# Row numbers by shells of cells, bf16 score sums in three parts, a fourth gather buffer and paired squares in a vision tower on one Trainium2 core

## The chip, the cores and the metric

The kernel runs on one core of a Trainium2 chip. The metric is the device time of one execution in microseconds (us). The core has five engines that run their own programs and meet only at semaphores: TensorE (PE, matrix products; PEld is its weight load), VectorE (DVE), ScalarE (ACT), GpSimd (POOL), which here does nothing but issue gathers, and SyncE (SP), which issues the plain transfers.

## The reference

A vision tower over 64 images of 224x224, 197 tokens of width 64 each (12608 token rows). In order:

```python
h = patches @ W + b                      # 196 patches of 768 values, and a class token
h = h + attn(ln(h))                      # 16 query heads of 64, one k/v head, rope, rmsnorm, window 128
h = h + ffn(ln(h))                       # a shared and 8 routed experts (top 2), gelu, width 256
h = h + linear_attn(ln(h))               # gated, 8 heads of 8
h = h + memory_attn(ln(h))               # product keys, below
```

The last block is the one that matters here. For each token and each of 8 heads it scores 64 keys in each of two halves, takes the 16 best of each half, forms the 256 sums of pairs, takes the 16 best sums, weights them by a softmax, and adds up 16 rows (128 floats: key and value) of a table of 8 x 4096 rows:

```python
scores, idx = top_k(sim, 16)                       # sim: [2, b, n, 8, 64]
index = idx[0][..., :, None] + 64 * idx[1][..., None, :]
score = scores[0][..., :, None] + scores[1][..., None, :]
final, pk = top_k(score.reshape(..., 256), 16)
ind = take_along_axis(index, pk) + head * 4096
k = sum_k softmax(final) * keys_table[ind]         # v likewise
```

Then ordinary causal attention over the tokens of an image follows, with these k and v, and an output projection.

## The kernel before, in words

All values are fp32 unless said. The 12608 token rows are cut into 99 tiles of 128 rows. Work is of four kinds:

- **images** (`pair`): the first three blocks for two images, 48 stages each. In an image, the queries of two heads at a time (`n` = 0 to 7) are multiplied (L552), rotated by DVE (L1181), squared by ACT (L906) and summed over the 64 dimensions by PE with a column of ones (`squares`, L544), four products per `n`, one for each of two heads and two token halves.
- **front** of a tile: PE forms the scores of 16 half-heads (L724), ACT copies them (L987), DVE finds the 16 best of each half (L1346 to L1354), builds for each head the 50 pair sums that can be among the 16 best (L1378; CUTS and NC=50), beside them the 50 table row numbers of the same pairs (the same additions, second half of `pairs`), takes the 16 best (L1385 to L1401, their positions in `placef`), and then reads the row number of each of the 7 x 16 winners by comparing the position with `iota`, multiplying by the 50 row numbers and summing, one instruction of 50 elements for each winner (L1412, 112 for a tile, spread over OH_PIECES=11 pieces). L1416 casts them to `rows_at`, on which POOL waits.
- **gathers** (`head`, L1104): heads 1 to 7 of a tile are fetched from the table by 16 indirect DMAs each, so 112 for a tile and 11088 in all. Head g of tile b goes into one of SLOTS=3 buffers G, and POOL waits until ACT has scaled the head three before it (`scaled`). ACT scales the 16 rows by their weights (`scale`, L1024) and DVE sums them (`total`, L1469).
- **dense** for head 0 of a tile: instead of a gather, all 4096 weights are formed. PE turns the shifted scores (L732) and counts (L737), ACT copies them to `sT` and `rT` (L997, L998), PE spreads them over 128 table rows at a time with the 0/1 matrix `pick` (scores in fp32, L765; counts in bf16, L767), ACT exponentiates (L1004), DVE masks (L1452), PE multiplies with the table rows (L753). 16 steps for a tile.
- **reader** (`reader`): the final attention for two images.

The order is written out by hand. `schedule` interleaves the kinds by ticks: a trip has 3 tiles and 32 ticks for each; in each tick an engine runs one stage of the next image pair, a piece of the front of the next tile, a step of the dense part, a share of the reader, and the heads' gathers, scaling (spread over three ticks, one head behind the gather) and sums. Every engine follows this one order and none can overtake a wait. Trips 0 and 1 have no reader, trips 2 to 30 have all (29 full trips), trips 31 and 32 have no images. Before trip 0 the first image runs alone, then the first front, then the second image. DVE's share of the front counts 32 pieces (FRONT_REST=2 empty ones at the end), and its last row-number piece is the 27th, in tick 27.

## Time and profile before

| | |
|---|---|
| median of 3 runs | 15038.83 us (15028.8 to 15049.7) |
| the profiled execution | 14994.58 us, its trace spans 14992.6 us |
| PE / PE weight load / DVE / ACT / POOL busy | 78% / 66% / 65% / 54% / 71% |
| granted TensorE clock, mean | 0.635 of 2.4 GHz |

Busy means that an instruction of the engine was in progress; for POOL the 0.3 us between two gathers, in which nothing else can run, is not counted. The matrix products are pipelined, so their busy time overlaps the weight loads, and consecutive DVE instructions overlap by some tens of ns. In the chain of work that ended last each piece has only the time that was its own.

### The profile page before, as it was taken

How to read it: one execution, taken by the hardware profiler on the slowest of the kernel's cores; microseconds unless marked ns; L12 is line 12 of the kernel's file. 1: busy time of each engine (PE TensorE's matmuls, PEld its weight loads, DVE VectorE, ACT ScalarE, POOL GpSimd, SP SyncE). 2: the span in 40 equal slices, each digit the busy share in tenths (PEclk: the TensorE clock that was granted, in tenths of full speed). 3: DMA queues.
4: the chain of work that ended last, by engine and by line, in shares of the span. 5: the costliest groups of instructions: out<-in, count | busy, mean ns of one | idle time of the engine just before them, and what ended most of it. 6: DMA issues, size and time to landing. Idle time of an engine off the chain costs nothing.

```text
span 14992.6 us, 258243 instructions
## 1 busy us (share of the span) xinstructions
PE 11727.3 (78%) x63618; PEld 9951.4 (66%) x63618; DVE 9777.2 (65%) x56119; ACT 8048.7 (54%) x24870; POOL 10610.1 (71%) x11093
## 2 busy tenths in 40 slices
PE   6777878788888888788888877888888888888544
PEld 5666666667667667666766766666676666676433
DVE  4766666666666666666666666676666666666652
ACT  2555555555555555555555555555555555555432
POOL 1777777777777777777777777777777777777774
PEclk6666666666666656666666666666666666666555
DMA  1222222222222222222222222222222222222221
GB/s 36 76 74 80 80 73 78 79 74 77 78 78 72 79 75 76 79 77 72 79 78 72 81 79 79 73 77 78 74 78 77 74 80 77 73 78 78 78 74 48
DMA packets 599400, 1122.75 MB, mean 75 GB/s; under 512 B 279137, under 2 KB 284595, under 8 KB 597654
## 3 DMA queue, kind: packets, MB, share of 16 engines
q0 software_dynamic: 354816, 727.37, 18.8%
q1 hardware_dynamic: 242966, 377.42, 8.0%
q8 instruction: 574, 9.40, 0.3%
q14 instruction: 1044, 8.55, 0.2%
HBM read 1042.37 MB, written 63.72 MB: 74 GB/s over the span
## 4 chain that ended last, share of the span: by engine, by line
PE 37%; DVE 26%; ACT 17%; issue 11%; POOL 8%; DMA 0%; SPq 0%; ACTq 0%; DVEq 0%; POOLq 0%
ACT GW L1024 8%; POOL G L1104 8%; DVE kv_sum L1469 4%; DVE sims L1412 3%; PE ps L552 3%; PE ps_a L753 3%; PE ps L544 3%; PE ps L655 3%; DVE ranks L1350 2%; PE ps_d L765 2%; PE ps L646 2%; ACT P_hid L916 2%; PE ps_d L724 2%; PE ps L599 2%; PE ps L626 2%
## 5 line engine op out<-in xcount | busy, mean ns | idle before, releaser
L1104 POOL DMA_INDIRECT G<-in_table,rows_at x11088 | 10609.8, 957 | 4214.4 <-issue 3308.0
L1024 ACT ACTIVATE GW<-G,weight 128x128 f32<-128x128 f32 x11088 | 3647.9, 491 | 573.7 <-DMA G<-in_table,rows_at 394.9
L1412 DVE SCALAR_TENSOR_TENSOR sims<-iota,placef,pairs 128x50 f32<-128x50 f32 x11088 | 2223.3, 266 | 2.0
L1452 DVE SCALAR_TENSOR_TENSOR E<-ps_d,E 128x256 f32<-128x256 f32 x1584 | 666.2, 421 | 2190.5 <-ACT E L1004 2176.7
L753 PE MATMUL ps_a<-T,E 128*128 128x128 f32 x6336 | 1619.9, 402 | 233.6 <-DVE E L1452 229.6
L1469 DVE TENSOR_REDUCE kv_sum<-GW 128x128 f32<-128x2048 f32 x693 | 1577.0, 2276 | 334.4 <-ACT GW L1024 334.4
L753 PEld LDWEIGHTS ps_a<-T,E 128*128 128x128 f32 x6336 | 1306.3, 287 | 480.7 <-issue 470.8
L765 PE MATMUL ps_d<-sT,c_pick 128*128 128x128 f32 x6336 | 1486.1, 381 | 15.5 <-ACT sims L987 15.5
L765 PEld LDWEIGHTS ps_d<-sT,c_pick 128*128 128x128 f32 x6336 | 1325.2, 290 | 62.6 <-issue 62.6
L916 ACT ACTIVATE P_hid<-ps,nb,rq 99x99 f32<-99x99 f32 (+1 forms) x2048 | 948.3, 476 | 711.1 <-DVE nb L1215 702.4
L599 PE MATMUL ps<-v,PT 99*99 99x64 f32 x6144 | 830.8, 292 | 230.3 <-DVE O L1224 228.6
L655 PE MATMUL ps<-xT,c_wqq_w 64*128 64x198 f32 x2304 | 847.1, 515 | 138.0 <-ACT P_hid L949 138.0
L599 PEld LDWEIGHTS ps<-v,PT 99*99 99x99 f32 x6144 | 784.7, 212 | 249.7 <-DVE O L1224 225.5
L1412 DVE DVE_READ_ACCUMULATOR sims<-iota,placef,pairs 128x1 f32 x11088 | 889.6, 80 | 0.0
L521 PE MATMUL ps<-c_ident,xn 99*64 99x99 f32 x384 | 91.6, 338 | 960.2 <-DVE xn L1163 960.2
L646 PEld LDWEIGHTS ps<-c_w,P_hid 128*99 128x99 f32 x4608 | 696.4, 249 | 193.6 <-issue 154.3
L552 PE MATMUL ps<-xT,c_wqq_w 64*128 64x198 f32 x2048 | 819.7, 555 | 0.0
L544 PEld LDWEIGHTS ps<-ones,qsq_OT 64*99 64x99 f32 x4096 | 686.6, 268 | 180.8 <-ACT qsq_OT L906 112.5
L575 PE MATMUL ps<-kT,qr_late 128*99 128x99 f32 (+1 forms) x4096 | 799.8, 340 | 0.0
L646 PE MATMUL ps<-c_w,P_hid 128*99 128x64 f32 x4608 | 779.4, 341 | 19.5 <-ACT P_hid L949 19.5
L544 PE MATMUL ps<-ones,qsq_OT 64*99 64x1 f32 x4096 | 719.5, 295 | 66.6 <-ACT qsq_OT L906 64.4
L891 ACT ACTIVATE logs<-mv,eps_ln 99x2 f32<-99x2 f32 x320 | 94.5, 295 | 1239.1 <-DVE mv L1157 1236.5
(219 smaller groups left out, 22657.1 us busy)
## 6 DMA issues: line engine op xcount, KB each, us to landing
T<-dense_rows SPq DMA_DIRECT2D x792, 256.0 KB
G<-in_table,rows_at POOLq DMA_INDIRECT x11088
kv_rows<-kv_sum SPq DMA_DIRECT2D x99, 512.0 KB
r_kv<-kv_rows SPq DMA_DIRECT2D x64, 792.0 KB
pix<-in_pixT SPq DMA_DIRECT2D x66, 594.0 KB, 4.4
xb<-xn_rows SPq DMA_DIRECT2D x99, 32.0 KB
r_h<-h_rows SPq DMA_DIRECT2D x64, 49.5 KB
r_x<-xn_rows SPq DMA_DIRECT2D x64, 49.5 KB
```

Of the source, the lines that this page charges most:

```text
L544: mm = nc.tensor.matmul(ps[0][0:TT, QSS + t * HQ + hh:QSS + t * HQ + hh + 1], qsq[:, hh % (HQ // 2), tok(t)], ones[:], start=True, stop=True)
L552: mm = nc.tensor.matmul(ps[2 + n % 2][:, a * NP:(a + 1) * NP], wqq[:, 2 * n + a, :], xT, start=True, stop=True)
L599: mm = nc.tensor.matmul(o, PT[n % 2][:, col:col + TT], v[:, s, :], start=(s == 0), stop=(s == t))
L646: mm = nc.tensor.matmul(out, hid[:, e % KEEP, f, tok(t)], k["w2"][:, e, f, :], start=(f == 0), stop=(f == 1))
L655: mm = nc.tensor.matmul(ps[2 + e % 2][:, f * NP:(f + 1) * NP], w1[:, e, f * 128:(f + 1) * 128], xT_moe, start=True, stop=True)
L753: mm = nc.tensor.matmul(ps_a[:, h * 2 * D:(h + 1) * 2 * D], E[(n - 2) % 3][:, a * TILE:(a + 1) * TILE], T[at2 // GROUP % RING][:, at2 % GR ...
L765: mm = nc.tensor.matmul(bank[:, a * TILE:(a + 1) * TILE], pick[:, (at + a) * TILE:(at + a + 1) * TILE], sT[:, h * TILE:(h + 1) * TILE], st ...
L916: e = nc.scalar.activation(P[:, n % KEEP, a * w:(a + 1) * w], ps[2 + n % 2][0:TT, a * w:(a + 1) * w], ACT.Exp, scale=rq[:, t, hh:hh + 1], ...
L1024: ins = nc.scalar.activation(scaled_rows[:, :, j], rows[:, j * 2 * D:(j + 1) * 2 * D], ACT.Copy, scale=weight[b][:, g, j:j + 1])
L1104: pool.indirect_dma_start(G[(b * NG + g) % SLOTS][:, j * 128:(j + 1) * 128], None, c["table"], bass.IndirectOffsetOnAxis(ap=rows_at[b][:, ...
L1412: own.step(nc.vector.scalar_tensor_tensor(out=onehot[:, hh % HG, kk, :], in0=iota[:], scalar=placef[:, hh, kk:kk + 1], in1=pairs[:, 1, ND ...
L1469: added = nc.vector.tensor_reduce(kv_sum[:, :, hh, :], scaled_rows.rearrange("p (a d) k -> p a d k", a=2), AX.X, ALU.add)
```

## The change

1. **Shells.** The pair of ranks r and c can be among the 4 best only if (r+1)(c+1) is at most 4 (8 cells), among the 8 best only if at most 8 (20 cells). A second list of row numbers, `pair_rows`, is built for the 7 gathered heads in the order of these shells, with `cell_no` (made at setup) naming the original position of each. Winners 1 to 4 and 5 to 8 of all heads are read with three wide instructions each (compare, multiply, sum: 7 x 4 x 8 and 7 x 4 x 20 elements). The other 56 keep one instruction each. `pairs` loses its second half: the additions are made for 8 groups instead of 16 (7 instructions), and 14 more build `pair_rows`. OH_PIECES is 7, FRONT_REST 5.
2. **Three bf16 parts.** DVE splits the shifted scores into three bf16 parts (4 instructions, each after the one before), PE turns them by 3 bf16 products, ACT copies these and the counts in one instruction to `sr`, and a dense step has 3 bf16 products for each half in place of one fp32 product. `pick` is bf16.
3. **A fourth gather buffer.** SLOTS=4. The 21 heads of a trip use the buffers in the order SLOT; heads 3 to 14 wait for the head four before them, the others for three before, as until now.
4. **Squares for two heads.** ACT squares the two heads of a pair into the two halves of the partitions (2 instructions of 198 elements for one of 396), and PE sums both with one product of 128 rows and 2 columns for each token half: 2 products for 4.
5. Setup has 31 more small DVE instructions.

```diff
+SHELLS = (((0, 1, 0, 4), (1, 1, 0, 2), (2, 2, 0, 1)),
+          ((0, 1, 4, 4), (1, 1, 2, 2), (2, 2, 1, 1), (4, 4, 0, 1)),
+          ((0, 1, 8, 8), (1, 1, 4, 4), (2, 1, 2, 3), (3, 1, 2, 2), (4, 1, 1, 2), (5, 3, 1, 1), (8, 8, 0, 1)))
+NEAR = (8, 20, NC)
-FRONT_STEPS = 256
-FRONT_REST = 2
+FRONT_STEPS = 224
+FRONT_REST = 5
-SLOTS = 3
+SLOTS = 4
+SLOT = ((0, 1, 2, 3) * 3 + (0, 1, 2) * 3)
+BACK = ((3,) * 3 + (4,) * 12 + (3,) * 6)
-OH_PIECES = 11
+OH_PIECES = 7
...
-                            for hh in (2 * n, 2 * n + 1):
-                                for t in range(2):
-                                    mm = nc.tensor.matmul(ps[0][0:TT, QSS + t * HQ + hh:QSS + t * HQ + hh + 1], qsq[:, hh % (HQ // 2), tok(t)], ones[:], start=True, stop=True)
+                            for t in range(2):
+                                mm = nc.tensor.matmul(ps[0][0:TT, QSS + t * HQ + 2 * n:QSS + t * HQ + 2 * n + 2], qsq[:, n, tok(t)], ones[:], start=True, stop=True)
...
-                    for h in range(ND):
-                        mm = nc.tensor.transpose(ps_d[1][:, h * TILE:(h + 1) * TILE], shifted_sim[:, h].rearrange("p a k -> p (a k)"), k["ident"][:])
+                    for j in range(3):
+                        mm = nc.tensor.matmul(ps_d[1][:, j * TILE:(j + 1) * TILE], thirds[:, j, :], ident_b[:], start=True, stop=True)
...
-                                mm = nc.tensor.matmul(bank[:, a * TILE:(a + 1) * TILE], pick[:, (at + a) * TILE:(at + a + 1) * TILE], sT[:, h * TILE:(h + 1) * TILE], start=True, stop=True)
-                            for a in range(2):
-                                mm = nc.tensor.matmul(bank[:, (2 + a) * TILE:(3 + a) * TILE], pick_b[:, (at + a) * TILE:(at + a + 1) * TILE], rT[:, h * TILE:(h + 1) * TILE], start=True, stop=True)
+                                chunk = pick[:, (at + a) * TILE:(at + a + 1) * TILE]
+                                for j in range(3):
+                                    nc.tensor.matmul(bank[:, a * TILE:(a + 1) * TILE], chunk, sr[:, (2 - j) * TILE:(3 - j) * TILE], start=(j == 0), stop=(j == 2))
+                                mm = nc.tensor.matmul(bank[:, (2 + a) * TILE:(3 + a) * TILE], chunk, sr[:, 3 * TILE:4 * TILE], start=True, stop=True)
...
-                            nc.scalar.activation(qsq[:, 2 * n % (HQ // 2):2 * n % (HQ // 2) + 2, :].rearrange("p a t -> p (a t)"), ps[2 + n % 2][0:D, 0:2 * NP], ACT.Square).then_inc(S["q_sq"], 1)
+                            nc.scalar.activation(qsq[0:D, n, :], ps[2 + n % 2][0:D, 0:NP], ACT.Square)
+                            nc.scalar.activation(qsq[D:2 * D, n, :], ps[2 + n % 2][D:2 * D, NP:2 * NP], ACT.Square).then_inc(S["q_sq"], 1)
...
-                    nc.scalar.activation(sT[:], ps_d[1][:, 0:ND * TILE], ACT.Copy).then_inc(sT_ready, 1)
-                    nc.scalar.activation(rT[:], ps_d[1][:, ND * TILE:2 * ND * TILE], ACT.Copy).then_inc(rT_ready, 1)
+                    nc.scalar.activation(sr[:], ps_d[1][:], ACT.Copy).then_inc(rT_ready, 1)
...
-                    wait_apart(pool, scaled, t * NG + g + 1, met)
+                    wait_apart(pool, scaled, t * NG + g + 1 + SLOTS - BACK[b * NG + g], met)
...
+                    own.link(nc.vector.tensor_copy(thirds[:, 0, :], whole))
+                    own.link(nc.vector.tensor_tensor(rest[:], whole, thirds[:, 0, :], ALU.subtract))
+                    own.link(nc.vector.tensor_copy(thirds[:, 1, :], rest[:]))
+                    nc.vector.tensor_tensor(thirds[:, 2, :], rest[:], thirds[:, 1, :], ALU.subtract).then_inc(stage_ready, 1)
...
+                    for shell in SHELLS:
+                        for r0, rn, c0, n in shell:
+                            own.step(nc.vector.tensor_tensor(pair_rows[:, :, at:at + rn * n].rearrange("p g (r n) -> p g r n", r=rn),
+                                                             half[0][:, 1, ND:HV, r0:r0 + rn].unsqueeze(3).to_broadcast([TILE, NG, rn, n]),
+                                                             half[1][:, 1, ND:HV, c0:c0 + n].unsqueeze(2).to_broadcast([TILE, NG, rn, n]), ALU.add))
+                            at += rn * n
...
+                    for q in range(2):
+                        n, ks = NEAR[q], slice(4 * q, 4 * q + 4)
+                        shape = [TILE, NG, 4, n]
+                        one = near[q]
+                        own.step(nc.vector.tensor_tensor(one, cell_no[:, 0:n].unsqueeze(1).unsqueeze(1).to_broadcast(shape), placef[:, :, ks].unsqueeze(3).to_broadcast(shape), ALU.is_equal))
+                        own.wait()
+                        own.step(nc.vector.tensor_tensor(one, one, pair_rows[:, :, 0:n].unsqueeze(2).to_broadcast(shape), ALU.mult))
+                        own.wait()
+                        own.step(nc.vector.tensor_reduce(rowf[:, :, ks], one, AX.X, ALU.add))
+                    yield
...
-                        for j in range(piece * NG * TOPK // OH_PIECES, (piece + 1) * NG * TOPK // OH_PIECES):
-                            hh, kk = divmod(j, TOPK)
-                            own.step(nc.vector.scalar_tensor_tensor(out=onehot[:, hh % HG, kk, :], in0=iota[:], scalar=placef[:, hh, kk:kk + 1], in1=pairs[:, 1, ND + hh, :],
-                                                                    op0=ALU.is_equal, op1=ALU.mult, accum_out=rowf[:, hh, kk:kk + 1]))
+                        for j in range(piece * NG * 8 // OH_PIECES, (piece + 1) * NG * 8 // OH_PIECES):
+                            hh, kk = divmod(j, 8)
+                            own.step(nc.vector.scalar_tensor_tensor(out=onehot[:, hh % HG, kk, :], in0=cell_no[:], scalar=placef[:, hh, 8 + kk:9 + kk], in1=pair_rows[:, hh, :],
+                                                                    op0=ALU.is_equal, op1=ALU.mult, accum_out=rowf[:, hh, 8 + kk:9 + kk]))
```

## Rows read from the trace of the kernel before

**Rows 1.** First part of the profile's page: busy time of the engines.

```profile
span 14992.6 us, 258243 instructions
PE 11727.3 (78%) x63618; PEld 9951.4 (66%) x63618; DVE 9777.2 (65%) x56119; ACT 8048.7 (54%) x24870; POOL 10610.1 (71%) x11093
```

**Rows 2.** Busy time by stretches: start:end, length, engines (x instructions), granted clock, DMA.

```profile
503.00:946.00 443.00, 329.06 (x1745) 285.33 (x1745) 303.32 (x1780) 235.98 (x717) 336.61 (x350) 0.61 0.27 75
2275.00:13350.00 11075.00, 9021.15 (x49297) 7664.65 (x49297) 7476.63 (x42803) 6208.90 (x19139) 8045.83 (x8411) 0.64 0.28 77
8477.00:8920.00 443.00, 356.20 (x2003) 302.71 (x2001) 307.73 (x1767) 252.68 (x780) 329.34 (x345) 0.66 0.29 80
9363.00:9806.00 443.00, 362.73 (x1949) 307.16 (x1948) 293.03 (x1662) 244.22 (x752) 316.29 (x332) 0.63 0.27 75
14236.00:14679.00 443.00, 206.27 (x937) 164.46 (x936) 234.34 (x1473) 153.73 (x523) 336.01 (x352) 0.53 0.27 76
```

**Rows 3.** Waits of POOL, whole span: who waited for whom, us, times, longest.

```profile
POOL G L1104 <- ACT GW L1024: 487.3, 212, 91.6
POOL G L1104 <- DVE rows_at L1416: 419.1, 67, 219.6
```

**Rows 4.** The same view, first 503 us.

```profile
POOL G L1104 <- ACT GW L1024: 94.3, 4, 91.6
```

**Rows 5.** First and last gather (of 11088) in the order of time: start, length, idle before.

```profile
220.48 1.09 POOL L1104 DMA_INDIRECT G<-in_table,rows_at  x1 [219.58 <-DVE rows_at L1416]
...
14824.09 0.94 POOL L1104 DMA_INDIRECT G<-in_table,rows_at  x1 [0.30 <-issue]
```

**Rows 6.** Chain that ended last, ten full trips (5000 to 9433 us), shares by line.

```profile
by line: issue 9.8%; ACT GW L1024 9.1%; DVE sims L1412 4.3%; DVE kv_sum L1469 4.2%; PE ps_a L753 3.7%; PE ps L552 3.6%; PE ps L544 3.3%; PE ps L655 3.3%; DVE ranks L1350 2.8%; PE ps_d L765 2.6%; PE ps L646 2.5%; ACT P_hid L916 2.2%; PE ps_d
```

**Rows 7.** Single pieces of that chain: start, own time, work.

```profile
70.86 2.75 PE ps L544 x16
...
205.31 2.02 DVE sims L1412 x20
...
7040.10 0.85 PE ps_d L765 x4
7040.95 0.21 PE ps_d L767 x2
...
7065.60 1.72 PE ps_d L737 x16
```

**Rows 8.** Groups of DVE instructions by form: busy us, mean ns of one, idle before.

```profile
L1378 DVE TENSOR_TENSOR pairs<-half 128x256 f32<-128x256 f32 x99 | 41.0, 415 | 0.0
L1440 DVE TENSOR_REDUCE ssum<-ex 128x8 f32<-128x128 f32 x99 | 27.7, 280 | 2.8
L1357 DVE CAST half<-ranks 128x128 f32<-128x128 uint32 x99 | 22.7, 230 | 0.0
L1378 DVE TENSOR_TENSOR pairs<-half 128x48 f32<-128x48 f32 x99 | 19.8, 200 | 0.0
```

**Rows 9.** Groups of ACT instructions by form, same columns.

```profile
L906 ACT ACTIVATE qsq_OT<-ps 64x396 f32<-64x396 f32 x512 | 253.9, 496 | 857.8 <-DVE qr_late L1181 857.8
L1052 ACT ACTIVATE r_P<-ps_r,r_nb 99x198 f32<-99x198 f32 x512 | 212.9, 421 | 567.9 <-DVE r_nb L1494 567.0
L987 ACT ACTIVATE sims<-ps_d 128x512 f32<-128x512 f32 x198 | 110.7, 598 | 24.4 <-PE ps_d L724 23.5
L997 ACT ACTIVATE sT<-ps_d 128x128 f32<-128x128 f32 x99 | 30.0, 303 | 126.6 <-PE ps_d L737 104.9 <-issue 21.7
L998 ACT ACTIVATE rT<-ps_d 128x128 bf16<-128x128 f32 x99 | 28.0, 282 | 0.0
```

**Rows 10.** Order of time near 7048 us: a DVE instruction and the gather beside it.

```profile
7047.93 1.20 DVE L1433 TENSOR_TENSOR sims<-keys_k,idx_at 128x2048 bf16<-128x2048 bf16 x1
...
7048.05 1.88 POOL L1104 DMA_INDIRECT G<-in_table,rows_at  x1 [0.30 <-issue]
```

**Rows 11.** A wait of ACT in trips 0 and 1 (503 to 1389 us).

```profile
ACT GW L1024 <- DMA G<-in_table,rows_at: 73.3, 16, 9.1
```

More of the change, by code:

```diff
@@ L1122, in _ @@
                 dve.wait_ge(consts_in, CONSTS)
-                nc.vector.memset(ones[:], 1.0).then_inc(setup, 1)
+                for a in range(2):
+                    for c2 in range(2):
+                        nc.vector.memset(ones[a * D:(a + 1) * D, c2:c2 + 1], float(a == c2)).then_inc(setup, 1)
                 for t in range(2):
@@ L1127, in _ @@
                 nc.vector.tensor_copy(ident_b[:], k["ident"][:]).then_inc(setup, 1)
+                at = 0
+                for shell in SHELLS:
+                    for r0, rn, c0, n in shell:
+                        for r in range(r0, r0 + rn):
+                            first = sum(CUTS[0:r]) + c0
+                            nc.vector.tensor_copy(cell_no[:, at:at + n], iota[:, first:first + n]).then_inc(setup, 1)
+                            at += n
                 nc.vector.tensor_copy(keys_k[:, 0:NC, :], iota[:].unsqueeze(2).to_broadcast([TILE, NC, TOPK])).then_inc(setup, 1)
@@ L1376, in front @@
                         rn = CUTS.count(n)
-                        out = pr[:, :, at:at + rn * n].rearrange("p g (r n) -> p g r n", r=rn)
-                        own.step(nc.vector.tensor_tensor(out, f0[:, :, r0:r0 + rn].unsqueeze(3).to_broadcast([TILE, R, rn, n]),
-                                                         f1[:, :, 0:n].unsqueeze(2).to_broadcast([TILE, R, rn, n]), ALU.add))
+                        own.step(nc.vector.tensor_tensor(pairs[:, :, at:at + rn * n].rearrange("p g (r n) -> p g r n", r=rn),
+                                                         half[0][:, 0, :, r0:r0 + rn].unsqueeze(3).to_broadcast([TILE, HV, rn, n]),
+                                                         half[1][:, 0, :, 0:n].unsqueeze(2).to_broadcast([TILE, HV, rn, n]), ALU.add))
                         at += rn * n
                         r0 += rn
+                    at = 0
+                    for shell in SHELLS:
+                        for r0, rn, c0, n in shell:
+                            own.step(nc.vector.tensor_tensor(pair_rows[:, :, at:at + rn * n].rearrange("p g (r n) -> p g r n", r=rn),
+                                                             half[0][:, 1, ND:HV, r0:r0 + rn].unsqueeze(3).to_broadcast([TILE, NG, rn, n]),
+                                                             half[1][:, 1, ND:HV, c0:c0 + n].unsqueeze(2).to_broadcast([TILE, NG, rn, n]), ALU.add))
+                            at += rn * n
                     yield
@@ L1384, in front @@
                     for hh in range(HV):
-                        own.step(nc.vector.max(best[:, hh, 0:8], pairs[:, 0, hh, :]))
+                        own.step(nc.vector.max(best[:, hh, 0:8], pairs[:, hh, :]))
                     yield
@@ L1388, in front @@
                     for hh in range(ND, HV):
-                        own.step(nc.vector.max_index(place[:, hh - ND, 0:8], best[:, hh, 0:8], pairs[:, 0, hh, :]))
+                        own.step(nc.vector.max_index(place[:, hh - ND, 0:8], best[:, hh, 0:8], pairs[:, hh, :]))
                     yield
                     for hh in range(HV):
-                        own.step(nc.vector.match_replace(pairs2[:, hh, :], best[:, hh, 0:8], pairs[:, 0, hh, :], LOWEST))
+                        own.step(nc.vector.match_replace(pairs2[:, hh, :], best[:, hh, 0:8], pairs[:, hh, :], LOWEST))
                     yield
```

46 lines of the change are left out of this document (22 added, 24 removed).

## The prediction

> **What bounds the kernel now.** I read the busy times first [rows 1]: no engine is full, though POOL is nearer to it than its 71% says, because each gather is followed by 0.30 us in which nothing else runs [rows 5]. Gathers without the waits: from the first start to the last end are 14825.0 - 220.5 = 14604.5 us [rows 5]; less 487.3 + 419.1 - 219.6 = 686.8 us of waits [rows 3], that is 13917.8 us for 11088, or 1.255 us each. Then the stretches. Over 25 full trips 8411 gathers took 11075 us, so a trip of 336 takes 442.4 us [rows 2], while its gathers need 336 x 1.255 = 421.8. A full trip is therefore not bound by POOL; some 21 us of each are POOL waiting. Trips 0 and 1, which have no reader, and the last trips, which have no images, run at 350 to 352 gathers in 443 us [rows 2], the pace of the gathers, and there it is ACT that waits for rows of the table [rows 11].
>
> What sets the 442.4 us is told by the chain [rows 6]: it goes from engine to engine, no line has 10% of it, POOL has none, and PE, DVE and ACT work for each other in an order that none can change. Such a chain shortens by the part of the saved work that lies on it. The span, taken apart along POOL, is 220.5 before the first gather, 686.8 of waits, 13917.8 of gathers and 167.6 after the last one, together 14992.7. The waits are what a faster rest can take away. 94.3 of them are at the start [rows 4], the other 592 in the 29 full trips.
>
> **The change part by part**, first for a full trip of three tiles.
>
> *Row numbers.* Removed: 56 of 112 single instructions in a tile, at 2.02 / 10 = 0.20 us each (20 pieces are ten instructions with their accumulator reads) [rows 7], 11.2 us. Added: for an fp32 instruction with two SBUF tensors 48 elements take 200 ns and 256 take 415 [rows 8], so 150 ns and 1.03 ns for an element. 224 elements: 381 ns, 560: 729. The sums go by 280 ns at 128 elements [rows 8] and the same slope: 379 and 725. Together 2 x 381 + 379 + 2 x 729 + 725 = 3.3 us, and 3.4 with the waits between them, since each needs the one before. Pair sums: 7 instructions lose 400 elements, 0.4 us; 14 new ones with 350 elements are 2.5 us by their durations. Neighbours overlap, so the net is between 1.0 and 2.1; I take 1.5, because short instructions overlap most. Three parts: two casts at 230 and two subtractions of 128 elements at 282 [rows 8], 1.0, with the waits 1.1. DVE has thus 11.2 - 3.4 - 1.5 - 1.1 = 5.2 us less in a tile (4.5 to 6), 15.6 in a trip. The single instructions are 4.3% of 442.4 = 19.0 us of the chain [rows 6], of 3 x 112 x 0.20 = 67.2 that they take: 28%. At that share the chain loses 4.4 us.
>
> *Squares.* 16 records of L544 took 2.75 us [rows 7], so a pair of heads 1.38; half goes, 0.69 x 16 = 11 us in a trip. A product of 128 rows has not been seen with one or two columns, but L544 has 99 columns of weights to load whatever the rows, so I take half, and for the bound a quarter. The chain has 3.3% = 14.6 us of it [rows 6]: 7.3 less. ACT now needs two instructions of 198 elements for one of 396. A 198 element one costs 421 at L1052, or, on the line between 303 at 128 and 496 at 396, 354 [rows 9]: 16 times 212 to 346 ns, 3.4 to 5.5 us in a trip. ACT's share on the chain, by L1024 with 9.1% = 40 us of 336 x 0.49 = 165, is 24%: 1 us more.
>
> *Score sums.* A dense step took 0.85 for the fp32 pairs and 0.21 for the bf16 pair, 1.06 us [rows 7]. It will be eight bf16 products at 1.72 / 16 = 0.107 us [rows 7], 0.86: 19% less, 9.6 us in a trip. On the chain are 2.6% for L765 and in proportion 0.6% for L767, 14.3 us: 2.7 less. The three turns instead of one fp32 turn are 0.2 us in a tile, between the tiles, and hidden. One ACT copy of 512 elements at 598 replaces 303 + 282 [rows 9], no change; PE waited for both before, so its wait is the same. If the fp32 weights had been loaded under other products, the gain would be zero at the least.
>
> *The fourth buffer and the earlier row numbers.* `rows_at` comes in tick 24 instead of 27, some 14 us earlier, and 12 of 21 heads may be gathered one head sooner. Both shorten waits of POOL, and POOL is not on the chain of a full trip, so they bring nothing there. They pay at the ends. Before the second image is through, POOL has filled its buffers and waits 91.6 us [rows 4]; now it gathers 16 more rows first, 16 x 1.25 = 20 us. When the last full trip ends POOL can be up to one head further; I count half of that, 10 us.
>
> *New waits.* DVE waits inside the three parts and inside the six wide instructions. Behind them are only its own pieces of the tick (image, dense mask, sums), and the bubbles are in the prices. `stage_ready` comes a microsecond later, for a PE step at the first tick of the next tile, some twenty ticks away. SP and its queue are passed by nothing.
>
> *The start.* The first front is 5.2 us shorter, the first image 8 x 0.69 = 5.5; 31 small setup instructions cost about 3: the first gather is at 213. The second image is 5.5 shorter, the fourth buffer gives 20. In all 33 us, and trips 0 and 1, at the pace of the gathers, carry it on.
>
> **The sum.** The old chain, with the new prices, is 4.4 + 7.3 + 2.7 - 1 = 13.4 us shorter: 429.0. Another chain can be the longest then, never a shorter one: I give 2 us back for it. TensorE's granted clock was 0.64 in full trips with PE busy for 81% and 0.53 in the last ones with 47% [rows 2]; PE will be busy for 79%, so the clock falls by about a hundredth. The stretch at 0.66 had 345 gathers and that at 0.63 had 332 [rows 2], 3.8% for three hundredths or 5.6 us for one, as an upper end, since a gather more or less comes from elsewhere too; the lower end is 0, and I take 1.4. A full trip gets 10 us shorter, 432.4, still 10 above the gathers. 29 x 10 + 33 + 10 = 333: the span becomes 14660. The median of the runs lies 15038.8 - 14994.6 = 44 above the profiled execution: **14700 us**.
>
> The gathers themselves get a little slower. One took 1.88 us instead of 0.94 beside a DVE instruction of 1.20 us with two SBUF inputs [rows 10]. Over all, POOL's mean is 10610.1 / 11093 = 0.956 [rows 1], 0.016 above 0.94 or 1.6 us in a tile, against at least 2.4 (L1433 and its twin) + 1.9 (L1378) us of such instructions: a share of at most 0.37. The four wide ones add 2.2 us in a tile, so 0.8 of gather (0 to 1.7). With 10 us of room in a full trip that costs nothing. The Trainium skill (SBUF — State Buffer, "Who interferes with whom") says that a DVE instruction with two SBUF inputs contends with GpSimd instructions that read SBUF, and that casts in a two-port mode shut GpSimd out for their whole length. By that rule at its full length the four wide instructions cost 2.2 us of gather in a tile and the two new casts 0.5 more, 267 in all, which speaks against the change where the gathers bind: the first rival below would be 14680 instead of 14490. The row, with 0.94 lost for 1.20, is near the rule; the mean shows far less, and the single instructions that go have two SBUF inputs as well.
>
> **The rivals.**
>
> *The gathers take over (0.17).* If the work saved counts in full or more, the rest falls under the gathers: for it speaks that POOL is within 5% of full, and that the reader's removal alone was enough in trips 0 and 1. Then 213 + (94.3 - 20 - 5.5) + 13918 + 99 x 0.8 + 168 = 14447, with the 44 14490, and some waits left: **14500**. Against it: the old chain needs 429.0 at least.
>
> *The chain moves aside (0.18).* DVE's and PE's pieces interleave, and what was just behind L1412 and L544 (L1469, L1024, L753 [rows 6]) may end last at once. With 4 of 13.4 us kept: 29 x 4 + 43 = 159, **14880**. If nothing at all is kept, only the 33 to 43 us of the ends, it is 15000 (0.06); that is also the case in which the change does not do what it says, such as a product of 128 rows that costs as much as two.
>
> *The clock falls (0.09), slower.* PE gets lighter and its steps shorter. If the granted clock falls from 0.64 to 0.60, at 5.6 us a hundredth a trip gains 22 us and loses 11.4: 29 x 11 - 43 = 276 more, **15310**. It decides from 2.3 hundredths on: (11.4 + 43 / 29) / 5.6. Against it: with PE busy for 47% the clock was still 0.53, and in trip 0, with 74%, 0.61 [rows 2]. The Trainium skill (TensorE: Matmul & The Clock Gate, "Part 1: The HAM clock gate") has the throttled half rate as the default, released by activity of PE; by it every product taken away works against the clock, and the stretches of rows 2 agree in direction.
>
> **How the numbers follow.** Forecast 0.50, the gathers 0.17, the chain aside 0.18, nothing kept 0.06, the clock 0.09. The range leaves out the last two and the far edges: low 14480 is the gathers' case, high 14900 the one with a third kept. The unknown prices (squares at a quarter: +3.6 us of chain, clock 0 to 5.6, ACT, pair sums) move the forecast by 29 x 4 = 120 each way, inside it. A measurement tells about 0.2%, 30 us. Faster by more: 0.50 + 0.17 + 0.18 = 0.85, and 0.02 of the 0.06, since the ends alone bring 33 to 43 us: 0.87. Within: the other 0.04. Slower: 0.09.
>
> **What would show it.** The first gather at 213 us, and 48 to 64 gathers before the next wait of about 69. L1412 at 5544 instructions of about 0.27 us, the wide ones at 0.38 and 0.73. L544 with 2048 records, 0.69 us for four in a row; eight bf16 products in 0.86. Full trips of 432 us, with POOL's waits down from 592 to about 300 (wrong if they are under 100: the gathers bind, or above 450: the chain moved). ACT waits for rows in full trips would show the gathers' rival, a granted clock under 0.62 the slower one. The chain should show L544 at half, L1412 near 2.5%.

## The result, and the profile after

The changed kernel takes 14831.3 us (median; 14817.5 to 14837.9) against 15038.7: a ratio of 0.9862, interval 0.9847 to 0.9877. It is 207 us faster where 339 were forecast, inside the range of 14480 to 14900. The profiled executions span 14836.1 and 14992.6, so the traces have 156 us of it to show, against 333 in the forecast's sum.

Busy time of the engines, first part of the page of the changed kernel, answering to [rows 1]:

```profile
span 14836.1 us, 252831 instructions
PE 11361.4 (77%) x64936; PEld 9591.2 (65%) x64936; DVE 9237.2 (62%) x47438; ACT 8207.2 (55%) x25283; POOL 10688.9 (72%) x11093
```

The waits of POOL over the whole span, answering to [rows 3]:

```profile
POOL G L1110 <- ACT GW L1030: 412.4, 112, 68.0
POOL G L1110 <- DVE rows_at L1450: 221.0, 14, 213.3
```

Its first and last gather, answering to [rows 5]:

```profile
214.20 1.09 POOL L1110 DMA_INDIRECT G<-in_table,rows_at  x1 [213.30 <-DVE rows_at L1450]
...
14667.22 0.94 POOL L1110 DMA_INDIRECT G<-in_table,rows_at  x1 [0.30 <-issue]
```

Trip 0 and the 25 full trips, the view of [rows 2] (start:end, length, busy time of PE, PEld, DVE, ACT, POOL, clock, DMA):

```profile
503.00:946.00 443.00, 329.23 (x1847) 281.88 (x1848) 299.08 (x1596) 249.75 (x756) 336.94 (x349) 0.60 0.28 78
2275.00:13350.00 11075.00, 8841.33 (x50858) 7483.72 (x50857) 7130.26 (x36505) 6411.38 (x19711) 8191.47 (x8498) 0.63 0.28 77
```

Taken apart along POOL as in the prediction: 214.2 before the first gather, 412.4 + 221.0 - 213.3 = 420.1 of waits (68.0 of them at the start), 167.9 after the last gather's end at 14668.2, and so 14668.2 - 214.2 - 420.1 = 14033.9 of gathers, 1.266 us each. The start came as forecast (213, and a wait of 69, after 64 gathers). A full trip is 11075 x 336 / 8498 = 437.9 us, 4.5 shorter and not 10, and 352 us of waits are left in the full trips, where about 300 were forecast. The waits for the row numbers, some 7 us a trip before, are nearly gone; those for ACT went from 487.3 - 94.3 = 393 us to 412.4 - 68.0 = 344.

The gathers as taken apart here are 116 us longer in all, 1.17 us a tile. This sum holds two things, as the lines of the two pages and of the waits show, before and after:

```profile
L1104 POOL DMA_INDIRECT G<-in_table,rows_at x11088 | 10609.8, 957 | 4214.4 <-issue 3308.0
POOL G L1104 <- issue: 3308.0, 10809, 0.7
```

```profile
L1110 POOL DMA_INDIRECT G<-in_table,rows_at x11088 | 10688.6, 964 | 3978.7 <-issue 3345.3
POOL G L1110 <- issue: 3345.3, 10962, 0.7
```

The durations grew by 79 us, 0.80 us a tile, just what was reckoned (0.8, bounds 0 to 1.7). The other 37 us are pauses between gathers: 153 more of them are counted as pauses, because there are 153 fewer waits in which they would be hidden.

The single prices held, ACT's squares a little under theirs (332 ns for 354 to 421). DVE's groups by form (the wide instructions, and the single ones at half their number), and ACT's two squares:

```profile
L1446 DVE SCALAR_TENSOR_TENSOR sims<-cell_no,placef,pair_rows 128x50 f32<-128x50 f32 x5544 | 1120.4, 266 | 1.7
L1438 DVE TENSOR_TENSOR sims<-sims,pair_rows 128x560 f32<-128x560 f32 x99 | 73.9, 747 | 3.4
L1436 DVE TENSOR_TENSOR sims<-cell_no,placef 128x224 f32<-128x224 f32 x99 | 37.6, 380 | 0.0
```

```profile
L912 ACT ACTIVATE qsq_OT<-ps 64x198 f32<-64x198 f32 x512 | 170.3, 333 | 759.7 <-DVE qr_late L1196 755.6
L913 ACT ACTIVATE qsq_OT<-ps 64x198 f32<-64x198 f32 x512 | 169.8, 332 | 6.0
```

A dense step is eight bf16 products from 7004.09 to 7004.92, 0.83 us (PE in the order of time: start, length):

```profile
7004.09 0.50 PE L772 MATMUL ps_d<-sr,c_pick 128*128 128x128 bf16 x3
7004.39 0.31 PE L773 MATMUL ps_d<-sr,c_pick 128*128 128x128 bf16 x1
7004.49 0.52 PE L772 MATMUL ps_d<-sr,c_pick 128*128 128x128 bf16 x3
7004.81 0.31 PE L773 MATMUL ps_d<-sr,c_pick 128*128 128x128 bf16 x1
```

So the instructions cost what was reckoned and the trip gained less than half. What did not stay is the clock: 0.619 over the span, from 0.635, where a hundredth was allowed for. Products that were not touched became slower with it, as the second layer of the experts, whose mean was 341 ns in the kernel before, shows (some of it comes without a change of load: in E6 below, with PE's work as before, the mean is 351):

```profile
L654 PE MATMUL ps<-c_w,P_hid 128*99 128x64 f32 x4608 | 821.4, 354 | 26.8 <-ACT P_hid L956 26.8
```

The profile follows the chain that ended last back only a short way in the changed kernel, so the shares that the prediction named for L1412 and L544 on it can't be compared.

### The profile page after: what moved, and what is told of

Its sections match the earlier page's. It is cut to its first block and busy times, and to the rows that moved or that the text cites. A ratio compares the mean times of both kernels' runs of the same rounds, so it can differ in the third digit from the quotient of the medians.

```text
span 14836.1 us, 252831 instructions
## 1 busy us (share of the span) xinstructions
PE 11361.4 (77%) x64936; PEld 9591.2 (65%) x64936; DVE 9237.2 (62%) x47438; ACT 8207.2 (55%) x25283; POOL 10688.9 (72%) x11093
## 5 line engine op out<-in xcount | busy, mean ns | idle before, releaser
L1110 POOL DMA_INDIRECT G<-in_table,rows_at x11088 | 10688.6, 964 | 3978.7 <-issue 3345.3
L772 PE MATMUL ps_d<-sr,c_pick 128*128 128x128 bf16 x9504 | 1322.1, 286 | 15.4 <-ACT sims L994 15.4
L772 PEld LDWEIGHTS ps_d<-sr,c_pick 128*128 128x128 bf16 x9504 | 1066.1, 135 | 129.7 <-issue 62.5
L1446 DVE SCALAR_TENSOR_TENSOR sims<-cell_no,placef,pair_rows 128x50 f32<-128x50 f32 x5544 | 1120.4, 266 | 1.7
L607 PE MATMUL ps<-v,PT 99*99 99x64 f32 x6144 | 866.3, 301 | 225.8 <-DVE O L1239 221.1
L663 PE MATMUL ps<-xT,c_wqq_w 64*128 64x198 f32 x2304 | 884.4, 534 | 112.3 <-ACT P_hid L956 112.3
L773 PE MATMUL ps_d<-sr,c_pick 128*128 128x128 bf16 x3168 | 903.8, 285 | 0.0
L654 PEld LDWEIGHTS ps<-c_w,P_hid 128*99 128x99 f32 x4608 | 735.0, 261 | 213.7 <-issue 167.7
L654 PE MATMUL ps<-c_w,P_hid 128*99 128x64 f32 x4608 | 821.4, 354 | 26.8 <-ACT P_hid L956 26.8
L560 PE MATMUL ps<-xT,c_wqq_w 64*128 64x198 f32 x2048 | 836.8, 564 | 0.0
L663 PEld LDWEIGHTS ps<-xT,c_wqq_w 64*128 64x128 f32 x2304 | 616.0, 298 | 203.4 <-ACT P_hid L956 153.3
L1361 DVE MAX8 half<-sims 128x8 f32<-128x64 f32 x3168 | 419.2, 209 | 516.8 <-ACT sims L994 516.7
```

Source lines behind the costliest of these rows:

```text
L560: mm = nc.tensor.matmul(ps[2 + n % 2][:, a * NP:(a + 1) * NP], wqq[:, 2 * n + a, :], xT, start=True, stop=True)
L607: mm = nc.tensor.matmul(o, PT[n % 2][:, col:col + TT], v[:, s, :], start=(s == 0), stop=(s == t))
L654: mm = nc.tensor.matmul(out, hid[:, e % KEEP, f, tok(t)], k["w2"][:, e, f, :], start=(f == 0), stop=(f == 1))
L663: mm = nc.tensor.matmul(ps[2 + e % 2][:, f * NP:(f + 1) * NP], w1[:, e, f * 128:(f + 1) * 128], xT_moe, start=True, stop=True)
L772: nc.tensor.matmul(bank[:, a * TILE:(a + 1) * TILE], chunk, sr[:, (2 - j) * TILE:(3 - j) * TILE], start=(j == 0), stop=(j == 2))
L773: mm = nc.tensor.matmul(bank[:, (2 + a) * TILE:(3 + a) * TILE], chunk, sr[:, 3 * TILE:4 * TILE], start=True, stop=True)
```

## The experiments

Each was timed against the kernel before on the same chip; the medians of before were 15037.5 (E1 to E4), 15027.8 (E5 to E8), 15038.7 (E9 to E11) and 15040.2 (E12), its granted clock 0.628 to 0.638. The ratios on record do not come exactly out of these medians (E1: 0.9898 by the medians, 0.9888 on record), so a gain is given both ways where it matters. Two theories and a smaller one stood against each other: A, the granted clock falls with PE's load and takes the gain; B, the chain moves aside whatever is saved; C, ACT's doubled squares eat the paired products.

### E1 to E4: one part at a time

The edits are the parts of the change by themselves: E1 has part 1, E2 part 2, E3 part 4 on the kernel before; E4 is the changed kernel with

```diff
-SLOTS = 4
-SLOT = ((0, 1, 2, 3) * 3 + (0, 1, 2) * 3)
-BACK = ((3,) * 3 + (4,) * 12 + (3,) * 6)
+SLOTS = 3
+SLOT = (0, 1, 2) * 7
+BACK = (3,) * 21
```

> The kernel before with the shells alone (part 1: wide instructions for winners 1 to 8, the separate list of row numbers, 7 pieces, 5 empty ones). DVE has 11.2 - 3.4 - 1.5 = 6.3 us less in a tile. The account of the prediction (28% of DVE's saving lies on the chain) gives 3 x 6.3 x 0.28 = 5.3 us for a full trip: 15039 - 29 x 5.3 - 3 = 14880. Theory A (the saving on the other engines was lost because TensorE's granted clock fell from 0.635 to 0.619 in the changed kernel) expects all of it here, 14880, with the clock at 0.635, since PE's work is the same. Theory B (the chain moves aside whichever engine is relieved) expects half, 14960.

> The kernel before with the bf16 score sums in three parts alone (part 2). The account of the prediction: 2.7 us less for PE on the chain, 0.9 more for DVE's four instructions, 1.8 us for a full trip: 14987. Theory A (clock) expects nothing or a loss, 15040 to 15060, with a lower granted clock (0.625), because PE's lighter steps cost it clock. Theory B expects 15010.

> The kernel before with the paired squares alone (part 4). The account of the prediction: 7.3 us less for PE, 1 more for ACT in a full trip, and 11 at the start: 15039 - 29 x 6.3 - 11 = 14845. Theory C (ACT's two instructions take 0.67 us where one took 0.50, and PE now waits for them: L552 waits 248 us for ACT where its forerunner L544 waited 64) expects 14980 or more, with that wait near 250 us in this kernel too. Theory A also expects little (14980), but with the granted clock at 0.625 or below and no new wait of PE for ACT.

> The changed kernel with three gather buffers instead of four (part 3 undone). The prediction has the fourth buffer worth 20 us at the start, up to 20 at the end of the full trips and nothing in them: 14831 + 30 = 14860, full trips unchanged at 438 us. The rival, that the buffer also shortens the full trips, expects more than 14890.

| | median us | ratio (interval) | clock |
|---|---|---|---|
| E1, shells alone | 14884.0 | 0.9888 (0.9867 to 0.9908) | 0.640 |
| E2, bf16 sums alone | 15028.0 | 0.9994 (0.9981 to 1.0007) | 0.617 |
| E3, paired squares alone | 14930.5 | 0.9918 (0.9897 to 0.9938) | 0.630 |
| E4, changed, three buffers | 14837.3 | 0.9856 (0.9836 to 0.9876) | 0.620 |

The shells gave 153 us (168 by the ratio), all that the account had for them (14880); B, with half, falls for this part. The bf16 sums gave nothing that can be told from no change, and of the single parts they alone have a clock well under that of before. With them PE is busy 8985.50 x 336 / 8388 = 359.9 us in a full trip, against 9021.15 x 336 / 8411 = 360.4 before, although by the prediction's prices 9.6 us of its work are gone:

```profile
2275.00:13350.00 11075.00, 8985.50 (x51706) 7595.04 (x51706) 7532.22 (x42925) 6214.77 (x19021) 8036.68 (x8388) 0.62 0.28 76
```

For E2 theory A had asked for 15040 to 15060 at 0.625. The squares gave 107 of 194 (123 by the ratio), between the account's 14845 and the 14980 of A and C. The buffer is worth 6 us by the medians and nothing by the ratios (0.9856 without, 0.9862 with), less than these runs tell apart. In its stretch it did what was forecast: the first long wait is 68.0 us with it and 87.4 without, as the two views of E4 show:

```profile
POOL G L1110 <- ACT GW L1030: 442.6, 229, 87.4
POOL G L1110 <- issue: 3314.7, 10858, 0.7
```

The 20 us are not in the end time. In sum it saves 22 us of POOL's waits after the first gather, and 31 us of pauses are counted in their place (3345.3 against 3314.7, 104 more of them); a full trip takes 437.9 us with it and 437.3 without.

Shells and squares alone add up to 260 us (0.0112 + 0.0082 = 0.0194 by the ratios). With the sums and the buffer added, the changed kernel has 207 (0.0138). So something in it costs the others.

### E5: the changed kernel without the bf16 sums

Part 2 undone, three buffers (the fp32 `pick`, 16 KB in each partition, takes the place of the fourth):

```diff
-        pick = sb("c_pick", [2 * NK, CHUNKS * TILE], BF16)
+        pick = sb("c_pick", [2 * NK, CHUNKS * TILE])
...
-                                for j in range(3):
-                                    nc.tensor.matmul(bank[:, a * TILE:(a + 1) * TILE], chunk, sr[:, (2 - j) * TILE:(3 - j) * TILE], start=(j == 0), stop=(j == 2))
+                                mm = nc.tensor.matmul(bank[:, a * TILE:(a + 1) * TILE], pick[:, (at + a) * TILE:(at + a + 1) * TILE], sT[:, h * TILE:(h + 1) * TILE], start=True, stop=True)
```

> The changed kernel without the bf16 sums (part 2 undone, so the fp32 sums of before) and with three buffers, since the fp32 matrix takes the fourth one's place. Alone, the shells brought 153 us, the squares 107, the bf16 sums 10 with the granted clock down from 0.635 to 0.617, and the fourth buffer 6. Theory A (the bf16 sums cost clock and so take back from the others) expects the two to add up: 15038 - 153 - 107 = 14778, clock near 0.635. Theory B (what is saved on two engines overlaps, whichever parts they are) expects the time of the changed kernel with three buffers, 14837 to 14850.

Measured: 14736.1 us, ratio 0.9807 (0.9789 to 0.9824), clock 0.640. That is 292 us under its before. By the ratios it is just the sum of the two parts (0.0193 against 0.0194), so they add up, as A had it, and B, which asked for 14837 to 14850, falls. The ratio with the sums is 0.9856 (E4). The bf16 sums cost the changed kernel about 0.5% (the ratios differ by 0.0049, some 75 us; by their intervals 35 to 115). The full trips of E5, in the view of [rows 2], are 11075 x 336 / 8580 = 433.7 us:

```profile
2275.00:13350.00 11075.00, 8877.70 (x48652) 7537.16 (x48650) 7134.26 (x36564) 6448.95 (x19948) 8265.97 (x8580) 0.65 0.28 78
```

PE is busy 347.7 us in such a trip, and 349.2 in one of E4, which has the lighter steps:

```profile
2275.00:13350.00 11075.00, 8842.83 (x50933) 7484.72 (x50931) 7145.29 (x36567) 6413.08 (x19732) 8213.81 (x8509) 0.63 0.28 77
```

### E6 and E7: the two sides of the paired squares

E6 splits ACT's instruction only; E7 halves PE's products only, and gives the second head of each pair the sum of the first.

```diff
-                            nc.scalar.activation(qsq[:, 2 * n % (HQ // 2):2 * n % (HQ // 2) + 2, :].rearrange("p a t -> p (a t)"), ps[2 + n % 2][0:D, 0:2 * NP], ACT.Square).then_inc(S["q_sq"], 1)
+                            nc.scalar.activation(qsq[:, 2 * n % (HQ // 2), :], ps[2 + n % 2][0:D, 0:NP], ACT.Square)
+                            nc.scalar.activation(qsq[:, 2 * n % (HQ // 2) + 1, :], ps[2 + n % 2][0:D, NP:2 * NP], ACT.Square).then_inc(S["q_sq"], 1)
```

```diff
-                            for hh in (2 * n, 2 * n + 1):
-                                for t in range(2):
-                                    mm = nc.tensor.matmul(ps[0][0:TT, QSS + t * HQ + hh:QSS + t * HQ + hh + 1], qsq[:, hh % (HQ // 2), tok(t)], ones[:], start=True, stop=True)
+                            for t in range(2):
+                                mm = nc.tensor.matmul(ps[0][0:TT, QSS + t * HQ + 2 * n:QSS + t * HQ + 2 * n + 2], qsq[:, 2 * n % (HQ // 2), tok(t)], ones[:], start=True, stop=True)
```

> The kernel before, with ACT's squares in two instructions of 198 elements instead of one of 396, and PE's four products as before. Measured in the changed kernel these are 332 + 333 ns for 496, 0.17 us more for each of 16 in a full trip, 2.7 us of ACT. The prediction's account (24% on the chain) gives 0.7 us for a full trip: 15038 + 20 = 15058. Theory C (ACT's second instruction lies in the path PE - DVE - ACT - PE of this stage in full length) expects 2.7 x 29 = 78 more, 15115.

> The kernel before, with ACT's one instruction as before and two products of 64 rows and 2 columns for each pair of heads instead of four (the sum of the second head of each pair is left out: it gets that of the first, so the output changes). The prediction's account: 7.3 us for a full trip and 11 at the start: 15038 - 223 = 14815. Theory C expects this, about 80 us below the 14930 of the paired squares with ACT's two instructions, and no new wait of PE for ACT. Theory A (clock) expects 14930 here too, with a clock of 0.63, since PE's load is that of the paired squares.

E6: 15040.6 us, ratio 1.0014 (1.0002 to 1.0026), as the account had it and not C's 78 us. E7: 14891.4 us, 0.9908 (0.9885 to 0.9931), clock 0.627. Halving the products is worth 136 us, not 223; ACT's side takes 13 of it by E6 (21 by the ratio). Theory C falls, although PE does wait more for ACT there: before, in the changed kernel, in E3 and in E7.

```profile
PE ps L544 <- ACT qsq_OT L906: 64.4, 94, 5.2
```

```profile
PE ps L552 <- ACT qsq_OT L913: 248.3, 160, 9.4
```

```profile
PE ps L543 <- ACT qsq_OT L906: 177.8, 162, 7.3
```

```profile
PE ps L543 <- ACT qsq_OT L905: 151.8, 122, 9.4
```

E7 has ACT's one instruction as before and the wait rose all the same, so it is not ACT's second instruction that makes it. It took the place of work that is gone: with its products halved PE arrives earlier at a path from DVE's rotation through ACT's square that is hardly shorter. That PE bounded the stage before is a reading of these waits.

### E8: the bf16 sums without DVE's split

```diff
-                    own.link(nc.vector.tensor_copy(thirds[:, 0, :], whole))
-                    own.link(nc.vector.tensor_tensor(rest[:], whole, thirds[:, 0, :], ALU.subtract))
-                    own.link(nc.vector.tensor_copy(thirds[:, 1, :], rest[:]))
-                    nc.vector.tensor_tensor(thirds[:, 2, :], rest[:], thirds[:, 1, :], ALU.subtract).then_inc(stage_ready, 1)
+                    nc.vector.tensor_copy(thirds[:, 0, :], whole).then_inc(stage_ready, 1)
```

One cast is left of the four instructions, and all three products take the same part, so the scores lack the two small parts.

> The kernel before, with PE's and ACT's side of the bf16 sums (eight bf16 products a step) but without DVE's split: one cast instead of four instructions, and all three products take the same part, so the scores are wrong by the two small parts. It takes away 0.84 us of DVE in a tile from the run with the bf16 sums alone (15028, clock 0.617). Theory A (their PE saving is eaten by the lower clock) expects 15010 to 15028 and a clock of 0.617 again. The rival, that DVE's four instructions in the middle of the front eat it, expects the prediction's 2.7 us for a full trip: 15038 - 78 = 14960 or less.

Measured: 15048.3 us, ratio 1.0013 (1.0004 to 1.0023), clock 0.610. That is 20 us over A's window and far over the rival's 14960. Without the split they bring even less. DVE's four instructions are not what eats them. Why the clock fell by 0.007 more, with the products the same in number and form, is open.

### E9 to E11: load that does nothing

If the clock follows PE's load, useless load should pay. E9 makes the six score products of a step twice in the changed kernel; E10 and E11 put one and four products of 128x512 ahead of each step of E5.

```diff
-                                for j in range(3):
-                                    nc.tensor.matmul(bank[:, a * TILE:(a + 1) * TILE], chunk, sr[:, (2 - j) * TILE:(3 - j) * TILE], start=(j == 0), stop=(j == 2))
+                                for _ in range(2):
+                                    for j in range(3):
+                                        nc.tensor.matmul(bank[:, a * TILE:(a + 1) * TILE], chunk, sr[:, (2 - j) * TILE:(3 - j) * TILE], start=(j == 0), stop=(j == 2))
```

```diff
+                            for _ in range(1):
+                                nc.tensor.matmul(bank[:], ident_b[:], keys_k[:, 0:32, :].rearrange("p k r -> p (k r)"), start=True, stop=True)
                             for a in range(2):
```

> The changed kernel, in which each dense step makes its six bf16 score products twice (the second time over the first, so nothing changes in the values): 14 products a step for 8. That is 6 x 0.107 = 0.64 us more of PE for each of 48 steps, 31 us in a full trip at 1.2 GHz. If PE's work only costs time, at the share of these steps that lies on the chain (19% to 40%) a full trip gets 6 to 12 us longer: 14831 + 170 to 350 = 15000 to 15180, the granted clock as it was (0.62). Theory A (the clock follows PE's work, and the fp32 sums had kept it up) expects the clock back at 0.64 or more and a time within 60 us of 14831.

> The run without the bf16 sums (14736, clock 0.640), with one product of 128 rows and 512 columns in bf16 ahead of each dense step, into the bank that the step then overwrites: pure load, 0.43 us at 1.2 GHz, 0.21 at 2.4, 10 to 20 us in a full trip. Work that only costs time: 4 to 8 us for a full trip at PE's 40% of the chain, 14850 to 14970. Theory A: the clock rises to 0.66 or more and gives it back, 14736 within 50.

> The same with four such products ahead of each dense step, 41 to 82 us of PE in a full trip. Work that only costs time: 16 to 33 us for a full trip, 15200 to 15700. Theory A: the clock rises clearly (0.75 or more), so that the other PE work takes up to a third less, and the time lies under 15000; if the clock rises and the time still grows by more than 260 us, the load costs more than the clock gives.

| | median us | ratio (interval) | clock |
|---|---|---|---|
| E9, changed, score products twice | 14701.3 | 0.9779 (0.9758 to 0.9800) | 0.679 |
| E10, E5 and one filler a step | 14653.7 | 0.9749 (0.9728 to 0.9769) | 0.683 |
| E11, E5 and four fillers a step | 14717.2 | 0.9792 (0.9771 to 0.9813) | 0.753 |

More work made the kernel faster, twice. E9 does everything that the changed kernel does and 9504 products more, and takes 130 us less. E10 is 82 us faster than E5 and the fastest version here, 2.5% under before and 1.2% under the changed kernel. With four fillers the clock rises on to 0.753, but their own time takes back most of it. All three left the account by which work only costs time far behind; E9 and E10 also lie under A's own windows (130 us for 60, 82 for 50), and E11 is as A had it. The same group of products as above, untouched in E9, went from 354 ns to

```profile
L654 PE MATMUL ps<-c_w,P_hid 128*99 128x64 f32 x4608 | 757.7, 333 | 18.8 <-ACT P_hid L957 18.6
```

and the full trips of E10 are 11075 x 336 / 8653 = 430.0 us:

```profile
2275.00:13350.00 11075.00, 8757.36 (x49813) 7449.63 (x50378) 7189.53 (x36810) 6504.30 (x20145) 8339.35 (x8653) 0.69 0.28 79
```

PE's busy time is lower than in E5 although its work is larger. The Trainium skill (TensorE: Matmul & The Clock Gate, "Part 1: The HAM clock gate") has the half rate as the default that activity releases. The runs agree in direction: products added moved the granted clock up (0.619 to 0.679, 0.640 to 0.683 to 0.753), products taken away moved it down, clearly for the sums (E2) and by little for the squares (E3 and E7, 0.626 to 0.633 beside 0.628 to 0.638 of before). No run delays PE by the time of a filler without work, so it is not shown how much of the gain is the clock and how much the moved order in time.

### E12: the filler in the changed kernel

The same filler as in E10, one a step, in the changed kernel with all its parts.

> The changed kernel, bf16 sums and four buffers included, with the one filler product of 512 columns ahead of each dense step (0.43 us at 1.2 GHz). The bf16 sums brought nothing on top of before and cost 95 us on top of the other parts (14831 against 14736), with the clock down by 0.02. If that is the clock alone, a filler that holds the clock at 0.67 or more lets their saving through: 14654 - 78 = 14580, down to where the gathers bind (14500). If the bf16 sums cost time in another way too (their DVE instructions, their place), this kernel stays above the filler run with fp32 sums, 14660 to 14750, at a clock near 0.67.

Measured: 14835.5 us, ratio 0.9872 (0.9849 to 0.9894), clock 0.660. Both expectations missed it: 14580 if the clock were all, and 14660 to 14750 if not. The clock is back above that of before, the group L654 is down from 354 to 336 ns, and nothing was gained over the 14831.3, though E9's doubled products had brought this same kernel 130 us, at 0.679. So the mean clock alone does not carry the explanation, and the bf16 sums cost 182 us against E10. Perhaps it matters where the clock is granted. The attention stage of both images of one trip (from the instruction that writes `kT` to the one that adds the output projection to `h`, by DVE's starts), the view of [rows 2], of the changed kernel,

```profile
5123.00:5206.80 83.80, 66.55 (x487) 59.71 (x487) 51.84 (x259) 51.27 (x182) 63.69 (x67) 0.79 0.25 69
5352.90:5429.60 76.70, 63.26 (x428) 57.13 (x428) 46.92 (x227) 47.79 (x171) 55.37 (x59) 0.71 0.25 69
```

of E9

```profile
5084.90:5164.90 80.00, 65.79 (x561) 59.32 (x561) 51.60 (x259) 51.09 (x183) 60.79 (x64) 0.85 0.25 69
5311.10:5382.10 71.00, 57.72 (x458) 51.98 (x458) 46.81 (x227) 47.52 (x171) 53.66 (x57) 0.83 0.26 73
```

and of E12:

```profile
5121.20:5203.40 82.20, 67.42 (x499) 58.55 (x499) 52.10 (x258) 51.43 (x182) 62.48 (x65) 0.80 0.26 69
5348.80:5426.60 77.80, 63.38 (x433) 54.44 (x433) 46.81 (x228) 47.57 (x171) 56.42 (x60) 0.76 0.25 69
```

160.5, 151.0 and 160.0 us. The means of the 25 full trips between 2275 and 13350 us, cut at the same instructions, say the same less strongly (us in a trip, and granted clock):

| stage | before | changed | E5 | E9 | E10 | E12 |
|---|---|---|---|---|---|---|
| start of image to kT (squares) | 91.9, 0.53 | 87.6, 0.53 | 87.4, 0.54 | 89.1, 0.60 | 88.5, 0.59 | 88.3, 0.58 |
| attention | 158.9, 0.78 | 160.4, 0.75 | 158.9, 0.76 | 157.3, 0.79 | 155.1, 0.81 | 159.9, 0.77 |
| to the experts' router | 22.0, 0.61 | 19.5, 0.63 | 19.6, 0.73 | 19.3, 0.87 | 19.2, 0.81 | 19.6, 0.75 |
| experts | 114.9, 0.59 | 116.4, 0.56 | 114.7, 0.59 | 114.6, 0.61 | 114.6, 0.61 | 115.4, 0.59 |
| linear attention | 54.9, 0.54 | 53.9, 0.55 | 53.5, 0.58 | 53.0, 0.63 | 53.0, 0.64 | 54.6, 0.65 |

Most of what the fillers gave is in the attention stage: 3.1 us from the changed kernel to E9 and 3.8 from E5 to E10, and 1.8 more in E9's experts; the squares' stage got 1.1 to 1.5 longer. In E12 the clock rose most where the stage did not follow (linear attention: 0.65 and 54.6 us) and by 0.02 in the attention stage, which lost 0.5 us. The bf16 sums show in the experts: 116.4 at 0.56 for 114.7 at 0.59 in E5, with less work beside them. This is a reading of traces, not an experiment, and differences of 2 us need care: E6, with PE's work and time as before, has 116.8 in the experts and 157.1 in attention. Why the same filler lifts the clock of the attention stage by 0.05 beside fp32 sums and by 0.02 beside bf16 sums is open, and so is how much of the 182 us is not clock at all.

## Why the prediction was right, and what in it was mis-sized

**The bound.** Right: the full trips are bound by a chain through three engines, not by the gathers (437.9 us for 336 x 1.266 = 425), and shells and squares, which touch no gather, each moved them. The ends came as reckoned (first gather 214.2 for 213, first wait 68.0 for 69, 167.9 after the last one).

**Row numbers.** Right, in its prices, and the rule that 28% of DVE's saving counts gave the time: 153 us in E1 (168 by the ratio), where the account has 29 x 5.3 + 3 = 157. The two profiled executions have less of it: a full trip of 438.4 us for 442.4, 4.0 for 5.3.

**Squares.** The mechanism is right, the size is not: 107 us for 194. Both steps of it are measured apart, 136 for the forecast 223 on PE and 13 for the forecast 20 on ACT. The term that was too large is the 7.3 us a trip, half of L544's 14.6 on the chain: when half of L544 is gone, PE waits for the path over DVE and ACT (64 us in all before, 152 in E7). The stage lost 3.2 us of a trip in E3 (91.9 to 88.7) with PE's products some 10 us shorter, and the experts got 2.8 longer (117.7, at 0.57 of the clock), so that a full trip of the trace is 440.0 us for 442.4. The bound with a quarter, 3.6 us a trip, was nearer.

**Score sums.** The step that failed most. Their 1.8 us a trip (2.7 on PE less DVE's share) were forecast as 52 us of gain; alone they brought 10, within the noise, and beside the other parts they cost some 75. The price of a step was right (0.83 for 0.86); what they do to the clock was not in the price of the part. The clock stood in the sum as one hundredth and 1.4 us a trip; it fell by 1.6 over the span, and E2 and E5 put nearly all of that (0.635 to 0.617, 0.640 to 0.620) on the sums, not on the squares. That the sums cost time in company is measured; that they cost it by the clock is what E9 and E10 speak for and E12 leaves open.

**The slower rival.** Its sign, a granted clock under 0.62, came (0.619), and the kernel is faster all the same: by its own price it needed 2.3 hundredths to decide and got 1.6. It was right in direction, and priced for the change as a whole, where one part made it.

**The fourth buffer.** 30 us forecast, 6 measured (none by the ratios), although the wait that it was to shorten is 20 us shorter.

**The gathers.** Their durations grew by 0.80 us a tile, as forecast, but not for the reason given, so part of this is luck. (By its own numbers the prediction's 1.6 us is 0.016 x 112 = 1.8.) Give the excess over 0.94 us of every gather of 1.0 us or more to the DVE group that overlaps it longest. Then 61 us of 216 stand beside the 14 short additions (L1401, 61 gathers, the longest of 2.90 us), 25 beside the wide instructions, and 110 beside the pair L1467 and L1471, which had 41 of 130 in the kernel before, where the short additions of L1378 had 29. The forecast counted only the four wide ones. Here one gather took 2.31 us beside the last of 7 and all of 14 short additions:

```profile
7027.75 2.31 POOL L1110 DMA_INDIRECT G<-in_table,rows_at  x1 [0.30 <-issue]
```

and DVE by starts in the same stretch:

```profile
7026.94 0.97 DVE L1393 TENSOR_TENSOR pairs<-half 128x128 f32<-128x128 f32 x7
7027.83 1.40 DVE L1401 TENSOR_TENSOR pair_rows<-half 128x28 f32<-128x28 f32 x14
```

The Trainium skill's rule (SBUF — State Buffer, "Who interferes with whom"), that a DVE instruction with two SBUF inputs contends with a GpSimd instruction that reads SBUF, agrees with this row; at its full length for the wide ones and the casts it asks for 2.7 us a tile, an estimate of the prediction, which the mean does not show.

**The sum.** With E1's 153, E3's 107, the buffer's 6 and the sums' loss of some 75 in company one has 191, measured 207; by the ratios 0.0112 + 0.0082 - 0.0049 = 0.0145, measured 0.0138. The largest misses are the squares (some 90 us too high) and the sums (some 125); the 3.4 us a trip that the forecast gave back for another chain and for the clock, 99 us in all, cover about half of them.

## What to carry to other kernels

Take a change of several parts apart before keeping it: here the version without one part is 0.6% faster than the whole. Where TensorE stands at half its clock most of the time, lighter products are not a gain by themselves; read the granted clock and the mean of an untouched group of products beside the time, and try a product that does nothing: here it paid in E9 and E10 and not in E12. Of a saving on an engine that is only the last of several in a stage, count what the next path leaves.

## What was not expected of the hardware

- Useless products made the kernel faster: 9504 of them by 130 us (14831.3 to 14701.3, clock 0.619 to 0.679), 1584 of 128x512 by 82 us (14736.1 to 14653.7, clock 0.640 to 0.683). With four times as many the clock is 0.753 and the time 14717.2.
- bf16 products in place of fp32 ones of the same shape went with 0.02 less granted clock in each of three settings: 0.635 to 0.617, 0.640 to 0.620, 0.683 to 0.660.
- The same filler that gave E10 82 us gave the changed kernel nothing (14835.5), with the clock up from 0.619 to 0.660.
- A gather beside a row of short DVE additions took 2.31 us for 0.94, and such rows stand beside more of the gathers' excess (61 us) than the wide instructions do (25).
- With 9.6 us of PE's work taken out of a full trip (an estimate from the price of a step), PE was busy for as long as before (359.9 us for 360.4, E2).
